# Relation rows of a graph network, made in a stage of their own or inside the edge loop

### What is the reference?

```python
# third layer: W of x_i and x_j - x_i, a batch norm, SiLU, a sum by node
e = jnp.concatenate((x_i, x_j - x_i), axis=1)
h = jnp.einsum('ec,oc->eo', e, W)
h = h * inv + (bn_beta - bn_mean * inv)
h = h * jax.nn.sigmoid(h)
x_out = jax.ops.segment_sum(h, row, num_segments=x_bk_c.shape[0])
x = _layernorm(x + x_out)
# fourth layer: 32 relations, a 64x64 weight for each
h_proj = jnp.einsum('nd,rde->rne', x, relation_weight)
t_r = h_proj[etype, src]
h_r = h_proj[etype, dst]
att = jnp.sum(t_r * jnp.tanh(h_r + efeat), axis=-1)
# softmax of att over each dst, weighted sum of x[src], two small products, layer norm
```

### Which lines change?

`relation_stage` goes. Inside the edge loop, VectorE takes a finished block, makes its mean, variance and a first guess of the reciprocal root. GpSimd refines the guess (three Newton steps), normalizes the block and splits it into planes. TensorE turns the planes later, between other steps, and multiplies them with the weight planes. ScalarE copies the products out of PSUM, and VectorE makes the 32 copies of each node's own row, 16 at a time. ScalarE issues the stores, 1 MB at a time. Two blocks' work follows in a tail of 15 steps after the loop. `EdgeRest` runs ahead of the loop. The weights are loaded and split in `ends_stage`. The two clears of `acc` and `wide` go from GpSimd to VectorE in `uncovered_stage`, and `x` is loaded from HBM in `attention_stage`.

```diff
 # ends_stage: weight planes
+                    if g == len(parts) // 3:
+                        dve.wait_ge(w_first, 1)
+                        v.tensor_tensor(w_left[:, :], w_raw[:, :], first_w, ALU.subtract)
+                        dve.drain().then_inc(w_left_ready, 1)
+                    if g == 3 * len(parts) // 4:
+                        dve.wait_ge(w_second, 1)
+                        v.tensor_tensor(third_w, w_left[:, :], second_w, ALU.subtract)
...
 # EdgeMessages, GpSimd
+        def node(h, s):
...
+            pool.wait_ge(self.stats_ready, b + 1)
+            for _newton in range(3):
+                g.tensor_tensor(self.step1[:, :], root, root, ALU.mult)
+                pool.drain()
+                g.tensor_tensor(self.step1[:, :], self.step1[:, :], var, ALU.mult)
+                pool.drain()
+                g.tensor_scalar(self.step1[:, :], self.step1[:, :], -0.5, 1.5, ALU.mult, ALU.add)
+                pool.drain()
+                g.tensor_tensor(root, root, self.step1[:, :], ALU.mult)
+                pool.drain()
+            node = self.node[:, s, :]
+            g.tensor_scalar(node, self.whole[:, s, :], mean, root, ALU.subtract, ALU.mult)
+            pool.wait_ge(self.back, b + 1)
...
+            g.tensor_copy(y[:, 0, 0, :], node)
+            g.tensor_copy(row, node)
+            g.tensor_tensor(self.left[:, :], node, y[:, 0, 0, :], ALU.subtract)
+            g.tensor_copy(y[:, 0, 1, :], self.left[:, :])
+            g.tensor_tensor(y[:, 1, :, :], broadcast(self.left[:, :], 1, 2), broadcast(y[:, 0, 1, :], 1, 2), ALU.subtract)
+            pool.drain().then_inc(self.y_ready, 1)
...
 # EdgeMessages, VectorE
         def take(h, s):
...
+            v.tensor_reduce(self.block[:, :], self.sum_ps[s][0:BLK, :].rearrange("p (k d) -> p d k", d=D), AX.X, ALU.add)
+            dve.drain().then_inc(self.added, 1)
+            v.scalar_tensor_tensor(out=self.whole[:, s, :], in0=self.block[:, :], scalar=self.cells.verdict[0:BLK, 0:1], in1=row,
+                                   op0=ALU.mult, op1=ALU.add)
+            v.bn_stats(self.stats[:, :], self.whole[:, s, :])
+            v.bn_aggr(self.mean_var[:, s, :], self.stats[:, :])
+            v.tensor_scalar(self.var[:, s, :], self.mean_var[:, s, 1:2], LN_EPS, None, ALU.add)
+            v.tensor_single_scalar(self.halved[:, :], self.var[:, s, :].bitcast(I32), 1, op=ALU.arith_shift_right)
+            v.tensor_scalar(self.scale[:, s, :].bitcast(I32), self.halved[:, :], -1.0, ROOT_GUESS, ALU.mult, ALU.add)
+            dve.drain().then_inc(self.stats_ready, 1)
...
+        def turned(h, s):
...
+            v.tensor_copy(self.x_t[:, s, :, 0:BLK], self.back_ps[1 - s][:, :, 0:BLK]).then_inc(self.xt_ready, 1)
+
+        def own_rows(h, k):
+            b, q = self.quarter(h, k, 3)
+            if q % 2 or not self.there(b):
+                return
+            half = q // 2
...
+                dve.wait_ge(self.out_stored[half], 32 * b)
...
+            v.tensor_scalar(self.out[:, half, :, D:2 * D], broadcast(own, 1, plan.rel // 2), 1.0, None, ALU.mult)\
+                .then_inc(self.own_ready, 1)
...
 # EdgeMessages, ScalarE
+        def relate(h, k):
+            b, q = self.quarter(h, k, 3)
...
+            half, part = divmod(q, 2)
+            act.wait_ge(self.product, self.quarters * b + q + 1)
...
+            into = self.out[:, half, part * self.per:(part + 1) * self.per, :]
+            nc.scalar.copy(into[:, :, 0:D], self.product_ps[part].rearrange("p (r d) -> p r d", d=D)).then_inc(self.taken, 1)
+            if part == 1:
+                act.drain()
+                act.wait_ge(self.own_ready, 2 * b + half + 1)
+                rows = self.out_rows[b][half]
+                for at, to in pieces(BLK):
+                    act.dma_start(rows[at:to], self.out[at:to, half, :, :]).then_inc(self.out_stored[half], 16)
...
 # EdgeMessages, TensorE
+        def turn(h, s):
...
+            pe.wait_ge(self.y_ready, b + 1)
+            pe.wait_ge(self.added, min(b + 4, plan.nb + 2) if isinstance(b, int) else b + 4)
+            for k in range(2):
+                last = nc.tensor.transpose(self.back_ps[1 - s][:, k, 0:BLK], self.y[:, s, k, :, :].rearrange("p k d -> p (k d)"),
+                                           self.ident16[0:BLK, 0:BLK])
+            last.then_inc(self.back, 1)
+
+        def products(b, q, s):
+            pe.wait_ge(self.xt_ready, b + 4)
...
+                pe.wait_ge(self.taken, 4 * b + q - 1)
...
+            into, cols = self.product_ps[q % 2], slice(q * CHUNK, (q + 1) * CHUNK)
+            for k in range(PLANES + 1):
+                nc.tensor.matmul(into, self.x_t[:, s, k // PLANES, 0:BLK], self.rel_w[:, k, cols], start=(k == 0), stop=False)
+            nc.tensor.matmul(into, self.x_t[0:D, s, 1, 0:BLK], self.rel_w[0:D, PLANES - 1, cols],
+                             start=False, stop=True).then_inc(self.product, 1)
+
+        def relate(h, k):
+            if k in (0, 4):
+                turn(h - 2 + k // 4, 1 - k // 4)
+            b, q = self.quarter(h, k, 2)
+            if self.there(b):
+                products(b, q, 1 if 2 <= k < 6 else 0)
...
 # uncovered_stage, VectorE
+                nc.vector.memset(chip.wide[:, :], -BIG)
+                nc.vector.memset(chip.acc[:, :], 0.0)
...
 # gnn_kernel
-        relation_stage(nc, plan, chip, rel, nodes, relations)
         uncovered_stage(nc, plan, chip, relations, efeat)
```

More of the change, by code:

```diff
@@ L40 @@
 KEY_SLOTS = 3
+ROOT_GUESS = float(0x5F3759DF)
 ROUNDER = 12582912.0
@@ L1690, in _, with ends_stage @@
                 v.tensor_tensor(diag[:, :, :], block_key[:, :, :], broadcast(number[:, :], 2, J), ALU.is_equal)
-def ends_stage(nc, plan, chip, w, x, planes, table):
+def ends_stage(nc, plan, chip, w, x, planes, table, rel_w, w_planes):
     nb, step = plan.nb, 4
@@ L1707, in ends_stage @@
             sem(n) for n in ("weights", "shift", "turned", "moved", "product", "taken", "both", "stored"))
+        rel = plan.rel
+        w_raw, w_left = (ctx.enter_context(nc.sbuf_tensor(f"ends_w_{n}", [P, rel * D], F32)) for n in ("raw", "left"))
+        w_loaded, w_first, w_left_ready, w_second = sem("w_loaded"), sem("w_first"), sem("w_left"), sem("w_second")
         turn_ps = [chip.psum[0:D, i * CHUNK:i * CHUNK + step * BLK] for i in range(2)]
@@ L1718, in _ @@
                 dve.drain().then_inc(weights_ready, 1)
+                first_w, second_w, third_w, mixed_w = (w_planes[:, k, :] for k in range(PLANES + 1))
                 dve.wait_ge(shift_ready, 1)
@@ L1740, in _ @@
             def _(act):
+                first_w, second_w, _third_w, mixed_w = (w_planes[:, k, :] for k in range(PLANES + 1))
                 for g, (i, j) in enumerate(parts):
@@ L1746, in _ @@
                     nc.scalar.copy(turned_x[:, g % 2, 0:n], turn_ps[g % 2][:, 0:n]).then_inc(moved, 1)
+                    if g == len(parts) // 6:
+                        act.wait_ge(w_loaded, 32)
+                        nc.scalar.copy(first_w, w_raw[:, :])
+                        act.drain().then_inc(w_first, 1)
+                        nc.scalar.copy(mixed_w[0:D, :], first_w[0:D, :])
+                    if g == len(parts) // 2:
+                        act.wait_ge(w_left_ready, 1)
+                        nc.scalar.copy(second_w, w_left[:, :])
+                        act.drain().then_inc(w_second, 1)
+                        nc.scalar.copy(mixed_w[D:P, :], second_w[D:P, :])
             @block.tensor
@@ L1777, in _ @@
             def _(sp):
+                for half in range(2):
+                    sp.dma_start(w_raw[half * D:(half + 1) * D, :].rearrange("d (r e) -> d r e", e=D),
+                                 rel_w.rearrange("r d e -> d r e")).then_inc(w_loaded, 16)
                 by_block = table.rearrange("(b p) f -> p b f", p=BLK)
@@ L1790, with __init__ @@
     GROUPS = 4
-    def __init__(self, nc, ctx, plan, chip, cells, planes, x):
+    def __init__(self, nc, ctx, plan, chip, cells, planes, x, rel_w, table):
         def sem(what):
@@ L1802, in __init__ @@
         n = self.n = plan.cells // G
-        assert plan.cells % G == 0 and plan.nb % 2 == 0 and plan.nb >= 6
+        assert plan.cells % G == 0 and plan.nb % 2 == 0 and plan.nb >= 8
         self.lines = sb("lines", [P, G, 2, n * P], bf16)
@@ L1809, in __init__ @@
         self.own = sb("own", [P, 1])
-        self.sums = sb("sums", [BLK, plan.nb, D])
+        self.rel_w, self.out_rows = rel_w, table[0:plan.n * plan.rel].rearrange(
+            "(b p t r) f -> b t p r f", b=plan.nb, p=BLK, t=2)
+        self.per = CHUNK // D
+        self.quarters = plan.rel // self.per
+        assert self.quarters == 4
+        self.stats, self.mean_var, self.scale = sb("stats", [BLK, 6]), sb("mean_var", [BLK, 2, 2]), sb("scale", [BLK, 2, 1])
+        self.var, self.halved, self.step1 = sb("var", [BLK, 2, 1]), sb("halved", [BLK, 1], I32), sb("step1", [BLK, 1])
```

(193 more changed lines are left out.)

199 lines of the change are left out of this document (28 added, 171 removed).

### Where does the old version spend its time?

The page is one execution under the profiler, slowest core; times in us unless marked ns, Lnnn a source line. Parts: engine busy times, 40 slices in busy tenths (PEclk is TensorE's granted clock), DMA queues, the critical chain, the costliest instruction groups (busy, mean ns, idle before and its releaser), DMA issues. The chain is left out here.

```text
span 5408.4 us, 151735 instructions
## 1 busy us (share of the span) xinstructions
PE 3848.2 (71%) x53685; PEld 3301.3 (61%) x53685; DVE 4189.4 (77%) x6976; ACT 2044.7 (38%) x3339; POOL 1608.2 (30%) x1667
## 2 busy tenths in 40 slices
PE   4728888789938867888884985666666666666664
PEld 4627777568837756888882325555555555555554
DVE  7779999556688878999996337777777777777775
ACT  0016666422210014666662433333333333333331
POOL 0020000000000000000001007777777777777770
PEclk9999999789969988999996995555555555555556
DMA  1013323235616636777773986555555555555551
GB/s 34 0 46 133 129 126 133 98 133 219 226 64 221 222 115 183 214 214 213 214 213 93 397 341 149 143 144 141 144 142 142 143 141 143 143 141 145 143 141 18
DMA packets 740003, 830.96 MB, mean 154 GB/s; under 512 B 602168, under 2 KB 610085, under 8 KB 714354
## 3 DMA queue, kind: packets, MB, share of 16 engines
q1 hardware_dynamic: 685942, 719.39, 42.7%
q0 software_dynamic: 53984, 110.54, 8.2%
HBM read 636.82 MB, written 192.88 MB: 153 GB/s over the span
## 5 line engine op out<-in xcount | busy, mean ns | idle before, releaser
L2610 POOL DMA_INDIRECT a_srow<-relations,a_idx x1616 | 1550.7, 960 | 493.9 <-issue 492.7
L2755 PE MATMUL psum<-a_planes,a_hot 128*128 128x64 bf16 x12120 | 755.4, 241 | 57.6 <-DVEq L2636 53.2
L2755 PEld LDWEIGHTS psum<-a_planes,a_hot 128*128 128x128 bf16 x12120 | 685.6, 129 | 109.0 <-issue 81.1
L911 PE MATMUL psum<-lin_planes,lin_counts 125*128 125x192 bf16 x7650 | 670.4, 248 | 11.1 <-ACT lin_counts L848 5.6
L911 PEld LDWEIGHTS psum<-lin_planes,lin_counts 125*128 125x128 bf16 x7650 | 640.2, 99 | 23.8 <-issue 13.9
L2787 PE MATMUL psum<-a_weight,a_srow 128*65 128x40 f32 x3232 | 394.0, 309 | 298.9 <-ACT a_weight L2731 298.9
L749 DVE TENSOR_TENSOR lin_room<-lin_hot_iota,lin_cur 125x1024 bf16<-125x1024 bf16 (+1 forms) x742 | 581.8, 855 | 22.7 <-issue 16.2
L2787 PEld LDWEIGHTS psum<-a_weight,a_srow 128*65 128x65 f32 x3232 | 370.6, 229 | 325.2 <-issue 325.2
L2722 ACT CAST a_planes<-psum 128x768 bf16<-128x768 f32 x202 | 161.4, 799 | 1017.2 <-DVEq L2631 1007.3
L848 ACT CAST lin_counts<-psum 128x500 bf16<-128x500 f32 (+1 forms) x689 | 410.3, 710 | 285.4 <-PE psum L893 281.3
L1987 PE MATMUL psum<-e_now,e_lines 125*128 125x64 bf16 x8100 | 476.4, 193 | 42.9 <-DVE e_lines L1869 40.9
(11 more groups left out here) (418 smaller groups left out, 7034.0 us busy)
## 6 DMA issues: line engine op xcount, KB each, us to landing
e_lines<-edge_keys SPq DMA_DIRECT2D x200, 832.0 KB, 5.1
lin_counts<-count_store SPq DMA_DIRECT2D x100, 1600.0 KB, 6.2
relations<-r_rows SPq DMA_DIRECT2D x49, 2048.0 KB, 6.3
count_store<-lin_counts SPq DMA_DIRECT2D x50, 1600.0 KB, 5.2
a_win<-relations SPq DMA_DIRECT2D x808, 96.0 KB
a_keys<-pair_keys SPq DMA_DIRECT2D x202, 256.0 KB, 4.1
a_ef<-in_edge_attr_dram SPq DMA_DIRECT2D x201, 256.0 KB
a_srow<-relations,a_idx POOLq DMA_INDIRECT x1616
```

Of the source, the lines that this page charges most:

```text
L911: last = self.nc.tensor.matmul(lin.sum_ps[s], lin.counts[0:BLK, s, h, :], lin.planes[0:BLK, h, :], start=(h == 0), stop=(h == plan.nb - 1))
L2610: pool.indirect_dma_start(out=srow[:, b, j, 0:2 * D], out_offset=None, in_=table, in_offset=bass.IndirectOffsetOnAxis(ap=idx[:, b, j:j + 1 ...
L2755: last = nc.tensor.matmul(head_ps[b][:, j * D:(j + 1) * D], hot[:, b, c, j * P:(j + 1) * P], planes[:, b, k, q, c, :], start=(c == 0 and k ...
```

### How long did it take before?

| | |
|---|---|
| median of three runs | 5404.1 us (5403.22 to 5435.45) |
| the profiled execution's own time | 5410.17 us |
| its span in the profile | 5408.4 us |
| busy: PE, DVE, ACT, POOL | 71%, 77%, 38%, 30% |
| granted TensorE clock, mean | 0.764 |
| DMA, mean over the span | 154 GB/s |
| edge loop, about | 2080 to 2880 us |
| relation stage with its loads, about | 2930 to 3228 us |
| attention, from about | 3245 us |

### What did the forecast say?

The prediction took TensorE to bound the edge loop at about 18.9 us a block: 5404 - 348 removed + 160 for 50 longer blocks + 73 coming back = 5289 us, range 5235 to 5365.

### What happened to the run time?

Slower: a run takes 1.1% more time than it did.

The changed kernel takes 5464.9 us (median of six runs, 5452.9 to 5488.4), the kernel before 5403.4 us beside it (six runs). The ratio is 1.0111, with a 95% interval of 1.009 to 1.0133. It was forecast at 5289 us and is 61 us slower instead.

A forecast was written before the change was run, and what follows sets the result against it.

The forecast's parts named there:

- TensorE takes over the bound, at about 18.9 us a block: Edge loop: 20 added matmuls a block bring TensorE from 14.0 to 18.7 us, above VectorE's 17.9; a block takes about 18.9.
- The 0.22 us of the forecast: Matmuls moved into the edge loop: streaming 512 columns alone may take near 0.22 us; 0.26 us each was seen.
- 50 blocks cost some 160 us more: Edge loop: at about 18.9 us a block instead of about 15.7, 50 blocks add some 160 us.
- 348 us go, and 73 us come back: From loop's end to relation stage's end 348 us go; leftover edges 20, tail 35, clears 10, weight planes 8 come back.
- 348 - 35 = 313: After the loop: 348 us up to the relation stage's end go, a tail of the last two blocks costs 35.
- 28 forecast: Ahead of the loop: leftover edges cost 20 us, weight planes in the ends stage 8.
- 10 forecast: Clears moved to VectorE: claimed to cost 10 us.
- VectorE and GpSimd hinder each other and stores delay the key loads: Edge loop, strongest rival: a block takes 22.5 us, the time is about 5470 us; slower by over 1% had chance 0.06.

### Why was the prediction wrong?

**The main cause.** TensorE's loop of 1622 instructions a turn was fetched again in 18 of 21 turns, nine packets of 16 KB each, and such a turn took 47.8 us instead of the 37.5 us of the turns without fetching. With the loop's first instruction moved to the start of a code block, and no instruction of the loop changed, no turn behind the second fetched and the kernel took 5317 us instead of 5465 (before: 5403). The last 21 turns of the two profiles add up to 973 and 801 us: 172 us of fetching and of what it brings. Contention from the added work is ruled out as this cause: in the run without fetching GpSimd and DMA were busier and the turns shorter, and the kernel before, given 48 more small matmuls a turn and put where its loop reaches into an eighth block, slowed from 5408 to 5457 us (about 38 us of it between runs with the same clock in the last stage) with none of the relation work in its loop.

**"TensorE takes over the bound, at about 18.9 us a block."** This is the step that failed: it added up what the engines do and took for granted that their instructions are there. The 0.22 us of the forecast for streaming 512 columns stands in the trace of before: from 3060.81 us four such matmuls of the relation stage span 1.04 us, with 0.39 for the last, so they start 0.217 us apart. Where the instructions are there, the sum holds: 18.75 us a block in the changed kernel's own undisturbed turns, 19.1 with the loop at slot 0, TensorE busy 59.6 of 60 us and VectorE 57.6. Where they are fetched, TensorE idles 3.8 us after the branch back and 3.3 us at the next block (means of the 18 turns), the clock drops to 0.5 for 6.8 to 10.2 us once in each such turn, and a block takes 23.9 us.

**Why the change did that.** The 40 product matmuls and 4 transposes of a turn, with their waits, add 121 instructions to TensorE's turn. By an estimate from the run at slot 226, where 30 instructions lie between the two waits of a turn, code comes in blocks of 256 instructions, the 16 KB of a packet; the place of the loop's first instruction in its block is called its slot here. With 1501, the loop before touches at most seven blocks wherever it starts (255 + 1501 = 1756 of 1792). With 1622 it touches an eighth when it starts past slot 170. At slots 0 and 128 it did not fetch (5317 and 5314 us), at 226 it did (5461 us, like the changed kernel). The unmoved loop starts near 235, by an estimate: 19 matmuls and weight loads run between its two waits, and 28 in the kernel placed at 226. But reaching into an eighth block is not enough by itself. With one instruction more in a turn, a hint that announces the branch back, the unmoved loop ran 21 turns with no packet, and the kernel took 5314.6 us. So, by this estimate, a loop that touches eight blocks can run without fetching, and it fetched only where nothing announced the branch; why stays open.

Nor is it the way back as such that costs. The branch of the kernel before goes back over 1501 instructions, and its loop ran 21 turns with no packet, with TensorE never idle for more than 0.6 us behind the branch. The wait of 3.8 us stands only in the turns that fetch.

**"50 blocks cost some 160 us more."** Without fetching (its start moved to slot 0), the loop from its first to its last key comparison took 938 us against 791 before: 147 us. The term was right to 13 us. What it was off by came mostly from its base: it took a block of the kernel before at 15.7 us, and turns of 31.9 us are 16.0.

**348 us go, and 73 us come back.** The stretch from the loop's last key comparison to the start of the stage for uncovered edges fell from 358 to 56 us, 302 us, where the forecast has 348 - 35 = 313. The later start of the loop cost 18 us (28 forecast), the clears on VectorE about 8 (10 forecast), and the attention took 11 us more, of which the forecast had none. The sum is 5404 - 118 = 5286 us. One run at slot 0 took 5286.2 us; the other three took 5316 to 5323, for which the clock of the last stage, below, is the likely reason. So the account of the work was right, also in what it removed, and a cost outside of it turned the sign.

**"VectorE and GpSimd hinder each other and stores delay the key loads."** This rival gave 22.5 us a block and 5470 us. Its number came near (23.9 us, 5465 us) by luck, since its mechanism was not the cause: without fetching, a block took 19.1 us with the same GpSimd work and the same stores. Both effects exist in small and stay hidden. The key loads land after 6.6 us instead of 5.1 (medians), and a normalization on GpSimd takes 2.53 us beside a busy VectorE and 0.58 beside an idle one, while the four costliest operations of VectorE are at most 3% longer than before.

**A second cost of chance.** In the last stage, which no line of the change touches, the clock sometimes stays at 0.5 through 70 us of busy TensorE. The chain of waits of two kernels shows one pair of steps of it, first in the kernel before (start and duration in us), then in the changed kernel:

```profile
5336.22 1.92 PE psum L2888 x16
5338.15 1.00 PE psum L2878 x8
```

```profile
5385.22 3.60 PE psum L2935 x16
5388.82 1.84 PE psum L2925 x8
```

The same instructions take 1.92 and 3.60 us. This makes 31 us between the two profiles, from 5311 to 5408 us against 5358 to 5486 us. It comes in all kernels: the kernel before has runs of 5432 and 5435 us beside its 5403, the loop at slot 128 three of 5296 to 5297 and three of 5330 to 5332 us. It is part of the 61 us only as far as it fell to the changed kernel more often, which six runs don't tell.

### What carries over to other kernels?

Before putting work into an unrolled loop that an engine runs many times, count that engine's instructions of a turn, a matmul as two, and see how many code blocks (here, by the estimate above, of 256 instructions) they reach into from where the loop starts: in this case 1501 cost nothing, and 1622 cost 148 us, or nothing with the loop moved or the branch back announced. The sign to look for is a loop in which no engine is busy all the time, waits put down to "issue" or to an engine that had long been done, and packets on the instruction queue in every turn. Where a measured time contradicts a sum of well-priced rows, look at single turns first: three of 37.5 us among those of 47.8 us said that the work itself was not the cost.

### What did the runs show that was not expected?

- The hint for the branch back did not hide the fetching but ended it: no packet in any of 21 turns, 5314.6 us, one instruction more.
- A fetching turn costs more than its idle time. Some 7 us of idle TensorE became 10.3 us, since the clock fell to 0.5 near the end of the first wait and came back 6.8 to 10.2 us later.
- GpSimd's operations on one number a partition took long, up to 0.82 us on average, and the normalization of 64 numbers took 0.58 or 2.53 us. The mean of 1.59 us below mixes the two. All 13 that ran beside a busy VectorE took 2.53 us, and the 12 that ran while VectorE waited took 0.58. From 2400 to 3000 us of the changed kernel, and two single ones of it:

```profile
L1935 POOL TENSOR_SCALAR e_step<-e_step 125x1 f32<-125x1 f32 x76 | 62.1, 817 | 12.1 <-issue 12.1
...
L1940 POOL TENSOR_SCALAR e_node<-e_whole,e_mean_var,e_scale 125x64 f32<-125x64 f32 x25 | 39.9, 1594 | 4.5 <-issue 4.5
...
2417.02 2.53 POOL L1940 TENSOR_SCALAR e_node<-e_whole,e_mean_var,e_scale 125x64 f32<-125x64 f32 x1 [0.18 <-issue]
...
2436.11 0.58 POOL L1940 TENSOR_SCALAR e_node<-e_whole,e_mean_var,e_scale 125x64 f32<-125x64 f32 x1 [0.18 <-issue]
```

  They stay hidden: without fetching, TensorE was busy 59.6 of 60 us. But GpSimd was busy 47.8 of 60 us there, and by an estimate from these prices some fifteen more of the small operations in 60 us, 0.8 us each, would bring it near the bound.
- VectorE's clears of `wide` and `acc` (128x6656 each) took 5.61 us each, and the stage that holds them grew from 14.4 to 22.1 us.
- The last stage's clock differs from run to run of one kernel and is worth 31 to 35 us, more than half of the 61 us that the change cost.
